# First-matrix biases by way of DRAM, second matrices and zero-fills in parts over several beats, and one transpose ahead of loads, in a fused GNN and mixture-of-experts kernel

## The edit

One-row products with the biases are gone from `weight_rel`. All biases of the first matrices are loaded into 8 partitions, split into f16 halves there (ScalarE, VectorE), stored to DRAM, and copied from there into the last rows of the prepared matrices, after all 14 pieces are done; the first S unit and the second GNN wait for those 8 copies. Where a load of a piece waited for the third piece before it to be multiplied (for its bias row), it no longer does. The second matrices (`w2p` 2 MB, `w2` 1 MB), which were loaded whole in the second beat, are loaded in four parts each in beats 4 to 7 and 8 to 11. The zero-fills are issued at the end of beats, in parts of 16 tiles. The transpose `tr_f` (slot 8) now comes ahead of `adj_next` (slot 7 before, 9 now). The split of the rows of second biases (`brow`) moves one beat later.

```diff
-    "A": ({}, {"adj_next": 7}, {"tr_f": 8}, {}),
+    "A": ({}, {"adj_next": 9}, {"tr_f": 8}, {}),
...
+FILL_AT = {"first_biases": (3, 9, 1), "w2p_load": (4, 9, 4), "w2_load": (8, 9, 4)}
+
+ZERO_BEATS = (1, 4, 8)
...
+    zeros_in, ZEROS_FIRST, ZEROS = {}, [], []
+    at_end = ZERO_BEATS[-1] + 3
+    for k in range(XS):
+        first, rest = TILES[ROUTES[k]], TILES_MAX - TILES[ROUTES[k]]
+        cuts = [(k, at, min(ZERO_TILES, first - at)) for at in range(0, first, ZERO_TILES)]
+        for i, part in enumerate(cuts):
+            zeros_in.setdefault(ZERO_BEATS[k] + i, []).append(part)
+        ZEROS_FIRST.append(len(cuts))
+        if rest:
+            zeros_in.setdefault(at_end + k, []).append((k, first, rest))
+        ZEROS.append(len(cuts) + (rest > 0))
...
+                for name, (start, at, parts_) in FILL_AT.items():
+                    if at == s and 0 <= t - start < parts_:
+                        yield name, t - start
+                if s == SLOTS - 1:
+                    for part in zeros_in.get(t, ()):
+                        yield "zero", part
...
-                need(sp, w_rel, n - LASTS + 1)
...
-                sp.dma_start(bias_row(n), src).then_inc(bias_in[n % LASTS], 16)
+
+            def first_biases():
+
+                sp.wait_ge(setup_dve, 14)
+                sp.dma_start(bias_d[:, :, 0:PER_E], bias_hl[:, :, 0:PER_E]).then_inc(bias_out, 16)
+                sp.dma_start(bias_d[0:1, :, PER_E:ALL_B], bias_hl[0:1, :, PER_E:ALL_B]).then_inc(bias_out, 16)
+                sp.wait_ge(bias_out, 32)
+                sp.wait_ge(w_lo, PIECES)
+                row = slice(P - 1, P)
+                for h, (s_, p_, q_, g_) in enumerate(((w1s_h, w1_h[0], w1_h[1], gcn_h), (w1s_l, w1_l[0], w1_l[1], gcn_l))):
+                    at = 0
+                    for dst, n in ((p_[row].rearrange("u e k f -> u e (k f)"), K0 * P),
+                                   (q_[row].rearrange("u e k f -> u e (k f)"), K1 * P)):
+                        sp.dma_start(dst, bias_d[:, h, at:at + n].unsqueeze(0)).then_inc(bias_set, 16)
+                        at += n
+                    for dst, n in ((s_[row].rearrange("u k f -> u (k f)"), SH * P), (g_[row, WT], P)):
+                        sp.dma_start(dst, bias_d[0:1, h, at:at + n]).then_inc(bias_set, 16)
+                        at += n
...
-                    if b < 3 * XS:
-                        zero_rows(b)
+                if name == "zero":
+                    zero_rows(*b)
                 if name == "w_load":
                     weight_piece(b)
-                    if b == PIECES - 1:
-                        for layer, w in ((0, W2p), (1, W2)):
-                            sp.dma_start(w2[layer][:], w.rearrange("e (k p) d -> p e k d", p=P)).then_inc(w2_in[layer], 16)
+                if name == "first_biases":
+                    first_biases()
+                if name in ("w2p_load", "w2_load"):
+                    layer, w = (0, W2p) if name == "w2p_load" else (1, W2)
+                    es = slice(2 * b, 2 * b + 2)
+                    sp.dma_start(w2[layer][:, es], w[es].rearrange("e (k p) d -> p e k d", p=P)).then_inc(w2_in[layer], 16)
...
+                    if b == 2:
                         act.wait_ge(rows_in, 16 * ROWS_IN)
                         act.activation(brow[:], brow_f, ACT.Copy, scale=WSCALE).then_inc(setup_hi, 1)
+                        act.wait_ge(bias_in, 16 * 4)
+                        act.activation(bias_hl[:, 0, 0:PER_E], bias_f[:, 0:PER_E], ACT.Copy, scale=WSCALE)
+                        act.activation(bias_hl[0:1, 0, PER_E:ALL_B], bias_f[0:1, PER_E:ALL_B], ACT.Copy, scale=WSCALE)\
+                           .then_inc(setup_hi, 1)
...
+            def low_biases():
+                dve.wait_ge(setup_hi, 3)
...
+                for ps, at in ((slice(0, E), slice(0, PER_E)), (slice(0, 1), slice(PER_E, ALL_B))):
+                    dve.scalar_tensor_tensor(bias_hl[ps, 1, at], bias_f[ps, at], WSCALE, bias_hl[ps, 0, at], ALU.mult,
+                                             ALU.subtract).then_inc(setup_dve, 1)
...
-                pe.wait_ge(bias_in[n % LASTS], 16 * (n // LASTS + 1))
-                o, src, bias = prepared(n), stages[n % STAGES], bias_row(n)
-                if PIECE[n][0] == "g":
-                    pe.matmul(o, rel, src[:, 0:3], start=True, stop=False, skip_group_check=True)
-                    pe.matmul(o[:, WT], last_place, bias[:, WT * D:(WT + 1) * D], start=False, stop=True,
-                              skip_group_check=True).then_inc(w_rel, 1)
-                else:
-                    pe.matmul(o, rel, src, start=True, stop=False)
-                    pe.matmul(o, last_place, bias.rearrange("u (c d) -> u c d", c=C), start=False, stop=True)\
-                      .then_inc(w_rel, 1)
+                o, src = prepared(n), stages[n % STAGES]
+                pe.matmul(o, rel, src[:, 0:3] if PIECE[n][0] == "g" else src, start=True, stop=True).then_inc(w_rel, 1)
...
                         if b == 0:
-                            pe.wait_ge(w_lo, PIECES)
+                            pe.wait_ge(bias_set, 16 * 8)
```

More of the change, by code:

```diff
@@ L93, in mk_adj_ffn_kernel @@
     TILES_MAX = max(TILES.values())
-    assert TILES_MAX % 3 == 0
+    ZERO_TILES = 16
     EPP = C // K1
@@ L423, in mk_adj_ffn_kernel @@
             t[:].rearrange("p (c d) -> p c d", c=C) for t in (at_b, tg_b, het_b, d_b, o_b)]
-        STAGES, LASTS = len(stages), 3
-        stage_in, bias_in = sems("stage_in", STAGES), sems("bias_in", LASTS)
+        STAGES = len(stages)
+        stage_in = sems("stage_in", STAGES)
+        bias_in, bias_out, bias_set = sem("bias_in"), sem("bias_out"), sem("bias_set")
         w_rel, w_hi, w_lo = sem("w_rel"), sem("w_hi"), sem("w_lo")
@@ L509, in prepared @@
             return bank[:, 0:3] if PIECE[n][0] == "g" else bank
-        def bias_row(n):
-            return ysb[0:1, n % LASTS]
+        PER_E, ALL_B = (K0 + K1) * P, (K0 + K1 + SH + 1) * P
+        bias_f = w2[0].rearrange("p e k d -> p (e k d)")[0:E, 0:ALL_B]
+        bias_hl = w2[1].rearrange("p e k d -> p (e k d)").bitcast(F16)[0:E, 0:2 * ALL_B].rearrange("p (h n) -> p h n", h=2)
+        bias_d = nc.dram_tensor("biases", (E, 2, ALL_B), F16, kind="Internal").ap()
         block = ctx.enter_context(nc.Block())
@@ L535, in weight_piece @@
                         sp.dma_start(stage[:, k], src).then_inc(done, 16)
-                    sp.dma_start(bias_row(n)[:, WT * D:(WT + 1) * D], b_t.rearrange("(u d) -> u d", u=1))\
-                      .then_inc(bias_in[n % LASTS], 16)
                     return
@@ L542, in weight_piece @@
                     sp.dma_start(stage[:, j * k:(j + 1) * k], src.rearrange("d (k p) -> d k p", p=P)).then_inc(done, 16)
[L543 to L546, removed]
-                else:
-                    src = b1[e:e + EPP].rearrange("(u e) f -> u (e f)", u=1)
-                sp.dma_start(bias_row(n), src).then_inc(bias_in[n % LASTS], 16)
+            def first_biases():
[14 more added lines that the diff above has]
+                        at += n
             def setup():
@@ L562, in setup @@
                     weight_piece(n)
+                for dst, src in (
+                    (bias_f[:, 0:K0 * P], b1p), (bias_f[:, K0 * P:PER_E], b1),
+                    (bias_f[0:1, PER_E:PER_E + SH * P], b1s.rearrange("(u f) -> u f", u=1)),
+                    (bias_f[0:1, PER_E + SH * P:ALL_B], b_t.rearrange("(u d) -> u d", u=1)),
+                ):
+                    sp.dma_start(dst, src).then_inc(bias_in, 16)
                 load_x(1)
@@ L574, in setup, with zero_rows @@
                 load_x(3)
-            def zero_rows(n):
-                k, part = n // 3, n % 3
+            def zero_rows(k, first, n):
                 z = adj_b[:, 0].rearrange("p c d -> p (c d)").bitcast(F16)[:, 0:2 * D]
-                per = TILES_MAX * T // P // 3
                 sp.wait_ge(xs_zero, 1)
-                sp.dma_start(xs_d[k].rearrange("(p a) d -> p a d", p=P)[:, part * per:(part + 1) * per],
-                             z.unsqueeze(1).to_broadcast([P, per, 2 * D])).then_inc(xs_zeroed[k], 16)
+                sp.dma_start(xs_d[k][first * T:(first + n) * T].rearrange("(p a) d -> p a d", p=P),
+                             z.unsqueeze(1).to_broadcast([P, n * T // P, 2 * D])).then_inc(xs_zeroed[k], 16)
             def slots_in(n):
@@ L618, in _ @@
                         for k in range(XS):
-                            sp.wait_ge(xs_zeroed[k], 16 * 3)
+                            sp.wait_ge(xs_zeroed[k], 16 * ZEROS[k])
                     for h in range(gpt):
@@ L631, in _ @@
                     if b == 0:
-                        sp.wait_ge(setup_dve, 12)
+                        sp.wait_ge(setup_dve, 14)
                     if b == 1:
@@ L697, in scatter @@
                     if r < XS:
-                        pool.wait_ge(xs_zeroed[r], 16 * 3)
+                        pool.wait_ge(xs_zeroed[r], 16 * ZEROS_FIRST[r])
```

(20 more changed lines are left out.)

## The program it belongs to

```python
x = x + gnn_attention(layernorm(x), adj, W, a)          # softmax of scores + log(adj)
x = x + ffn0(layernorm(x))   # gelu(x @ W1s + b1s) @ W2s + b2s, and for the two best of 8 experts
                             # (gelu(x @ W1p[e] + b1p[e]) @ W2p[e] + b2p[e]) * weight; hidden width 512
x = x + gnn_gated(layernorm(x), adj, W_t, b_t, W_h, theta)   # gate = sigmoid(x @ W_t + b_t)
x = x + ffn1(layernorm(x))   # sum over the two best of 8 experts of
                             # gelu(x @ W1[e] + b1[e]) @ W2[e] + b2[e]; hidden width 256
```

## Where the time went without the edit

| | |
|---|---|
| median of three runs | 977.34 us |
| the profiled execution's own time | 975.84 us |
| its span in the profile | 973.9 us |
| TensorE matmul busy | 759.2 us (78%) |
| GpSimd busy | 556.8 us (57%) |
| VectorE busy | 534.7 us (55%) |
| ScalarE busy | 416.9 us (43%) |
| mean granted TensorE clock | 0.888 |
| zero-fills `xs<-adj_b`: 9 of 1024 KB each | 5.9 us from issue to landing |
| loads `adj_a<-in_adj`: 16 of 128 KB each | 2.1 us from issue to landing |

### One profiled run, no edit

One profiled execution on the slowest core, in us unless ns is written; L12 is line 12 of the kernel. 1 busy time (PEld: TensorE's weight loads), 2 busy tenths in 40 slices (PEclk: granted clock), 3 DMA queues, 4 the chain that ended last, 5 costly groups with the idle time before them and its releaser, 6 DMA issues.

```text
span 973.9 us, 23307 instructions
## 1 busy us (share of the span) xinstructions
PE 759.2 (78%) x7786; PEld 661.3 (68%) x7786; DVE 534.7 (55%) x2134; ACT 416.9 (43%) x704; POOL 556.8 (57%) x585
## 2 busy tenths in 40 slices
PE   6975777999999999879999989869619978017700
PEld 2342565889989989679998979868619867017600
DVE  2383975574454675567798668868675434001111
ACT  1131533555555555535676547547425633003300
POOL 2000266027661167747771677777777776777775
PEclk9895987999999999999999999989959979559955
DMA  3357246544454145345575566479448988247622
GB/s 90 101 155 207 72 124 153 126 112 121 91 119 77 44 81 111 84 104 108 131 145 99 121 134 143 112 138 205 117 108 171 179 167 170 83 97 169 162 73 73
DMA packets 252033, 118.77 MB, mean 122 GB/s; under 512 B 163172, under 2 KB 241033, under 8 KB 251926
## 3 DMA queue, kind: packets, MB, share of 16 engines
q1 hardware_dynamic: 235542, 83.71, 41.3%
q0 software_dynamic: 16384, 33.59, 12.9%
HBM read 32.30 MB, written 51.38 MB: 86 GB/s over the span
## 4 chain that ended last, share of the span: by engine, by line
PE 24%; POOL 18%; issue 8%; DVE 4%; DMA 3%; ACT 2%; POOLq 0%; ACTq 0%; DVEq 0%; SPq 0%
POOL gy L717 11%; PE ps_y L1309 10%; POOL xs L702 7%; PE ps_h L1269 3%; DMA xs_t<-xs 3%; PE ps_h L1271 2%; PE ps_h L1270 2%; PE ps_s L1369 1%; PE ps_y L1300 1%; PE ps_s L1206 1%; PE ps_s L1208 1%; PE ps_s L1207 1%; PE ps_s L1156 1%; DMA xs<-xhl,slot_u 0%; ACT f_b L747 0%
## 5 line engine op out<-in xcount | busy, mean ns | idle before, releaser
L717 POOL DMA_INDIRECT gy<-ys,slot_u x256 | 248.8, 972 | 121.0 <-issue 77.4
L803 ACT ACTIVATE hid<-ps_h 128x512 f32<-128x512 f32 x304 | 179.1, 597 | 290.0 <-PE ps_h L1271 216.0
L702 POOL DMA_INDIRECT xs<-xhl,slot_u x256 | 258.0, 1008 | 79.0 <-issue 75.8
L1309 PE MATMUL ps_y<-w2p,hid 128*128 x1280 | 177.3, 283 | 4.3 <-ACT hid L803 4.3
L1309 PEld LDWEIGHTS ps_y<-w2p,hid 128*128 128x128 f32 x1280 | 157.5, 192 | 12.5 <-issue 4.7
L1269 PE MATMUL ps_h<-xs_t,w_h 128*128 128x128 f16 x320 | 65.9, 236 | 84.7 <-DMA xs_t<-xs 81.4
L1269 PE MATMUL ps_h<-xs_t,w1p_h 128*128 128x128 f16 x640 | 116.4, 220 | 9.0 <-DMA xs_t<-xs 5.5
L1270 PE MATMUL ps_h<-xs_t,w1p_h 128*128 128x128 f16 x640 | 116.4, 220 | 0.0
L1271 PE MATMUL ps_h<-xs_t,w1p_l 128*128 128x128 f16 x640 | 116.4, 220 | 0.0
L1309 PE MATMUL ps_y<-w,hid 128*128 x640 | 92.7, 291 | 2.4 <-ACT hid L803 2.4
L1269 PEld LDWEIGHTS ps_h<-xs_t,w_h 128*128 x320 | 33.7, 105 | 87.0 <-issue 86.0
(11 more groups left out here) (237 smaller groups left out, 1604.9 us busy)
## 6 DMA issues: line engine op xcount, KB each, us to landing
ys<-ysb SPq DMA_DIRECT2D x80, 256.0 KB
xs<-adj_b SPq DMA_DIRECT2D x9, 1024.0 KB, 5.9
X<-in_x SPq DMA_DIRECT2D x16, 256.0 KB, 3.3
xs<-xhl,slot_u POOLq DMA_INDIRECT x256, 2.2
gy<-ys,slot_u POOLq DMA_INDIRECT x256
result<-X SPq DMA_DIRECT2D x16, 256.0 KB
adj_a<-in_adj SPq DMA_DIRECT2D x16, 128.0 KB, 2.1
adj_b<-in_adj SPq DMA_DIRECT2D x32, 64.0 KB
```

The costliest lines, as they stand in the source:

```text
L702: pool.indirect_dma_start(xs_d[r % XS], bass.IndirectOffsetOnAxis(ap=slot_u[:, r, k, j:j + 1], axis=0), xhl_of(layer, START[layer, g] + j ...
L717: pool.indirect_dma_start(gy[:, n % 2, k, c, :], None, ys_d[layer, GROUP_OF[layer][b]], bass.IndirectOffsetOnAxis(ap=slot_u[:, r, k, c0 + ...
L803: act.activation(hid[b % 4][:], ps_h[b % 3][:], ACT.Gelu, scale=1.0 / WSCALE).then_inc(gelu, 1)
L1309: ins = pe.matmul(o, hid[q % 4][:, t], w, start=False, stop=last, skip_group_check=True)
```

## Timing with the edit

Run time went down by 2.7%.

The changed kernel takes 952.42 us (median of four runs, 951.61 to 952.93), the kernel before 977.59 us in the same session: 25.2 us less, a ratio of 0.9731 with a 95% interval of 0.9689 to 0.9773. The forecast was 959 us with a range of 949 to 970.

What follows compares the result with a forecast made beforehand. TensorE's path through the first 100 us was taken to move all that follows. Gap -13, clock -3, one-row products -6, other waits -1, DRAM wait +4, extra halves +1 gave -18 us: 959 us, range 949 to 970.

Steps and rivals of the forecast that it cites:

- the largest term: One-row products on TensorE in the start: about 14 us for 14 pieces, of which 6 us on the path.
- the clock term: TensorE's stretch after the first-transpose gap, 14.76 us of matmuls at clock 0.55: some 3 us back at the higher level.
- the new cost: Biases through DRAM before the first S product: some 12 us on SyncE, a TensorE wait of about 4 us.
- The gap at the first transpose: TensorE's 13.72 us wait for the first `xt_f` transpose, issued late by SyncE: about 13 us gone.
- The extra halves on VectorE: Extra bias halves on VectorE and ScalarE in the start: a cost of about 1 us.
- ScalarE's wait for the second-bias rows and SyncE's waits: ScalarE's earlier wait for `brow` and SyncE's waits for `w_rel` in the start: perhaps 1 us gained.
- The slower outcome: At the start, 14 us copies, few products on path, eight loads holding transposes 16 us: near 983 us; slower chance 0.06.

Runs made afterwards that it cites:

- the order part alone: Kernel before with only second matrices in four parts in beats 4 to 11, zero-fills in parts, transpose ahead of adjacency and row loads; 966.62 us.
- the bias part alone: Changed kernel with the old order of loads, zero-fills and transposes restored, biases still going through DRAM; 954.27 us, ratio 0.9765.

## Review

### Why the prediction was right, and where its terms were off

The forecast of 959 us and faster held: 952.42 us was measured, inside the range, and the place (the first 100 us, with all that follows moved by it) was right. The sum was less right than the total: the largest term was taken at a third of its size, the clock term came only in part, and the new cost was twice the forecast. That these errors partly offset each other is luck.

**The main cause is TensorE's time for the one-row products.** With one product of that shape put back for each of the 14 pieces of the changed kernel, and no load or wait with it, the kernel took 969.9 instead of 952.4 us: 17.5 of the 25.2 us. Leaving them out of the kernel before (which leaves out the biases) gave 16.7 us (960.8). The prediction counted 14 us of TensorE for them and put 6 of those on the path. The step that failed is the sentence that not all of their time was on the path, "I take 6"; the traces show 17.1 us at the fourth block, more than the whole 14.

Two things are in that. The 14 us rest on a misread row: its 1056 ns are the median of one of the two passes of a product, not of the pair. A pair took 1.05 or 2.0 us from start to start, by the level of the clock (1.05 at a granted clock of 1.00 from 54 to 58 us, 2.0 at 0.50 from 41 to 47 us). These rows of the kernel before show both, each for a product over 128 rows and the one-row product behind it:

```profile
15.63 2.08 PE L1182 MATMUL ps_h<-gy,xt_b 128*128 128x512 f32 x2
17.64 2.07 PE L1183 MATMUL ps_h<-ysb,xt_b 1*128 1x512 f32 x2
...
58.88 1.12 PE L1182 MATMUL ps_h<-gy,xt_b 128*128 128x512 f32 x2
59.93 1.12 PE L1183 MATMUL ps_h<-ysb,xt_b 1*128 1x512 f32 x2
```

Six of the twelve pairs ahead of the fourth block ran at the lower level, four in the first beat and two in the second, so those twelve alone took 18.3 us. And how much of it was on the path differs by beat. From 25 to 50 us TensorE was busy nearly without a break:

```profile
25.00:50.00 25.00, 23.54 (x52) 10.29 (x52) 8.07 (x28) 4.93 (x11) 1.01 (x1) 0.80 0.33 98
```

With the products put back in the changed kernel, the stretch between the first and second block grew by 11.9 us for 8.0 us of products (the rest goes with the clock, which by the durations of the rows stayed at the lower level to about 34 us instead of 17), and the next one by 3.5. The one between the third and fourth block grew by only 1.3 for 4.8 us more of TensorE's work, as TensorE had to wait for VectorE there anyway (6.5 us in two waits without the products, 2.97 with them). So "not all was on the path" was true of the third beat and false of the first two.

A product over one row costs TensorE what one over 128 rows costs: 2.00 against 2.01 us at the lower level and 1.05 against 1.05 at the higher in the rows above. The Trainium skill says the same in "TensorE: Matmul & The Clock Gate", section "Step-by-step: what each phase is for": throughput is set by the N columns that are streamed; the trace agrees, with the two pairs of times above.

**The gap at the first transpose was read rightly.** TensorE had waited 13.72 us for it, because SyncE issued it 14.8 us after its source was ready, behind 3 MB of second matrices and a zero-fill. It was put at 13 us, and the mark behind it gained 13.5. With the order part alone in the kernel before, the wait was gone and 11.0 us were won (966.6 us). But with the bias part alone, and the old order of loads, the kernel took 954.3 us and waited 1.72 us there: SyncE, no longer held by TensorE, had issued the 3 MB at 32 us. With the products left out of the kernel before and SyncE's waits kept, 13.80 us of wait stayed. So the new order closes the gap, and so do the freed waits; the two parts don't add up (11.0 and 23.4 apart, 25.2 together). The freed waits are worth nothing once the order is changed: put back, they left the time at 952.15 us.

**The clock term, 3 us, came only in part.** The prediction expected the stretch behind the gap to run at the higher level once the gap was closed. Before, that stretch ran from 84.86 to 97.52: 12.66 us, all of it busy TensorE, at a granted clock of 0.50. In the changed kernel it runs from 50.90, the first logits, to 62.42, where TensorE begins to wait for the copies: 11.52 us with 8.49 of busy TensorE at 0.71. TensorE's work fell by 4.2 us. 2.7 of those are the last two one-row products (2.0 and 0.7 us in the kernel before), which leaves about 1.5 us for the clock. But 3.0 us of a new wait for VectorE stand in the stretch, so it became only 1.1 us shorter. With the order part alone the clock was 0.83 there and the stretch took 10.2 us, 2.5 less than before with the same products: there the term came nearly whole. Why the level is lower in the changed kernel isn't settled. It fell during a wait of 5.38 us for VectorE just before, and a pair of passes took 2.05 us right behind it; but with the products left out of the kernel before, the first pair of passes after the 13.80 us wait took 2.05 us as well and from 72.1 us on the same kind of work ran at the higher level, without a wait.

**The way through DRAM cost twice what was forecast.** 4 us of wait were expected and 8.26 stand in the trace; without the copies (and so without those biases) the kernel took 944.8 us, 7.6 less. The 12 us from the second block's low half to the copies' landing were nearly right (10.3 in the trace, 60.36 to 70.68), though the transpose in them held SyncE for 1.3 us instead of 4.5. What was wrong is the other side of the difference: TensorE was to need 8.5 us from that low half to its S product, as in the kernel before (8.7 by its rows), but in the changed kernel it had nothing left to do from 62.4 us on, 2.1 us after it. The extra halves on VectorE, put at 1 us, cost it 1.7; with the split of the second-bias rows (0.55 us), which moved to the same place, 2.2 us stand ahead of the second block's statistics and of the softmax product that TensorE then waits for:

```profile
52.88 0.55 DVE L889 SCALAR_TENSOR_TENSOR brow<-xt_b,brow 8x384 f16<-8x384 f32 x1
53.46 1.68 DVE L892 SCALAR_TENSOR_TENSOR w<-w2p,w 8x768 f16<-8x768 f32 x2
...
57.45 1.09 PE L1212 MATMUL ps_s<-ident,pr_a 128*128 128x128 f32 x4 [3.03 <-DVE pr_a L974]
```

The sum as it came out, at the first S product: 17.1 us for the products, 3.4 for what else moved ahead of the fourth block, 13.5 for the gap, minus 7.1 (8.3 for the copies, less the 1.1 of the shorter stretch): 26.8 us, of which 25.2 reached the end. The 3.4 us are a matter of the clock and not of a wait that went away: between the second and third block the kernel before took 19.8 us, and the changed kernel with the products put back 16.3 for the same work, at granted clocks of 0.74 and 0.90. The 1 us that was forecast for ScalarE's wait for the second-bias rows and SyncE's waits does not show: ScalarE's wait of 6.59 us ended at 42.4 us, and TensorE had no idle time between 34.9 and 52.3.

The slower outcome that the prediction allowed for did not come either. Its eight smaller loads of second matrices at the ends of beats, at 2 us each, left no trace at the first expert product, which kept all 26.8 us. (Its own terms, 10 us for a longer wait, 16 for the loads and up to 6 for products off the path, come to 985 to 991 us and not to the 983 it gave.)

### What to carry to other kernels

A matmul with one row of contraction was as long as a full one. Adding a bias in that way counts in full where the other engines keep up with TensorE (23.5 us busy of 25 here), and hardly at all where TensorE waits for another engine anyway (1.3 of 4.8 us). Read its duration row by row at the clock level of the stretch, and look whether a row's median is that of one pass or of the whole product. When two parts of a change both release the same in-order queue, don't add their gains: test each alone, since here the new order and the freed waits each took away 12 us or more of the same 13.7. And when a side path through DRAM replaces work on the main engine, reckon its wait against the engine's new arrival time, not its old one; splitting the eight copies or starting them before the last piece would go for the 7.6 us that are left here, which was not tried.

### What the runs showed of the hardware

A transpose from on-chip memory that was issued right behind a 1 MB zero-fill held SyncE's queue for 3.9 to 4.5 us in the kernel before (six transposes, 77.9 to 162.0 us) and for 4.0 to 5.2 us with the bias part alone. A plain load right behind such a fill was held too, 3.7 us before and 3.8 in the changed kernel, so this is not special to the transpose. Issued ahead of the fill, the transposes of the changed kernel took 1.2 to 1.4 us of issue. By the median they landed after 6.5 us before and 3.1 in the changed kernel. The closing rows of the transposes' view to 200 us before, and to 180 us after:

```profile
DMA to landing us min/median/max: 4.5/6.5/8.2
...
DMA to landing us min/median/max: 3.0/3.1/5.1
```

A small DMA took less than the 2 us that the prediction gave the stores' landing: the last copy of biases ended its issue at 69.59 us and TensorE went on at 70.68, 1.1 us, and the stores to DRAM held SyncE for about as long (64.40 to 65.48). The Trainium skill, "DMA: Bandwidth & Descriptors", section "Anatomy of one DMA — SWDGE (gpsimd) path", puts the fixed part of a DMA near 2.0 us, for transfers issued from GpSimd; these two were issued from SyncE, and counted from the start of issue they took 1.4 and 1.7 us (69.33 to 70.68 and 63.75 to 65.48), under that figure. The scatters `xs<-xhl`, which GpSimd issues, took 2.2 us from issue to landing by the median in the kernel before, which agrees with it.

In the kernel before, TensorE's durations and its granted clock agree from about 34 us on: the clock was 0.50 from 41 to 47 us, and a pair took 2.0 us there. In the first 34 us they don't: the profile gives 1.00 but the four pairs there took 2.0 us as well, in this kernel and with the products put back in the changed one. For that stretch the level is read from the durations alone.

The level of TensorE's clock in the start differed between runs with the same instructions there: from 25 to 50 us it was 0.80 in the kernel before and 0.70 with the order part alone, and the third block came 3.9 us later in the latter. With the products put back in the changed kernel it was 0.93. A difference of a few microseconds between two single profiles of this kernel can be that and nothing else.
